# Loads of shell 0 on a second queue, filler matmuls in the waits for shells 1 to 3, and u's halves ahead of g's in a batch's chunk order

### What is the reference?

```python
h = jnp.maximum(_layernorm(x, axis=-1), 0.0)
HW = jnp.einsum('bnf,fo->bno', h, W)
A_norm = jax.nn.relu((A + A.T) * 0.5)
D = jnp.sum(A_norm, axis=1)
D_safe = jnp.where(D > 0, D, 1.0)
d_inv_sqrt = jnp.where(D > 0, D_safe ** (-0.5), 0.0)
DAD = d_inv_sqrt[:, None] * A_norm * d_inv_sqrt[None, :]
L_norm = jnp.eye(N, dtype=H.dtype) - DAD
out = jnp.einsum('nm,bmo->bno', L_norm, HW)
return x + jax.nn.relu(out)
```

### What was edited?

Three of shell 0's five column pieces are issued by ScalarE's queue instead of SyncE's. `PE_ORDER` has more W fillers between shell 0's transposes and a new kind V: fillers that write the PSUM bank of the next use, once it is free. In the loop ScalarE computes both `g_hi` after `u_hi` of the third chunk, VectorE runs `u_lo` of the third chunk ahead of `g_lo`, and TensorE's `times_w` of the first chunk of a batch stands at m = 8 instead of 10. Two of batch 1's `times_w` places move by one m.

```diff
         PE_ORDER = (
-            "W40 T0.0 T0.1 W12 T0.2 T0.3 T0.4 W20 T1.0 W6 T1.1 W6 P0.0 T1.2 P0.1 T1.3 P0.2 C0 M0.0 M0.1 "
-            "T2.0 M1.0 T2.1 P0.3 T2.2 T2.3 C1 M1.1 T3.0 M2.0 T3.1 P1.0 P1.1 T3.2 T3.3 P1.2 C2 P1.3 M2.1 "
+            "W40 T0.0 T0.1 W20 T0.2 T0.3 T0.4 W32 T1.0 W6 T1.1 W6 P0.0 T1.2 P0.1 T1.3 P0.2 C0 M0.0 M0.1 "
+            "V8 T2.0 M1.0 T2.1 P0.3 T2.2 T2.3 V8 C1 M1.1 V7 T3.0 V2 M2.0 T3.1 P1.0 P1.1 T3.2 T3.3 P1.2 "
...
+        def on_scalar_queue(k, j):
+
+            return k == 0 and (j < BPC or HALF <= j < HALF + BPC or j == NB - 1)
...
                 if j == k:
                     j, n = k + 1, n - 1
-                load_col(k, j, n, col_here[k][i])
+                if not on_scalar_queue(k, j):
+                    load_col(k, j, n, col_here[k][i])
...
                 normalize(b + 1, 1, 1 - par)
+                u_lo(c + 2, 2)
                 g_lo(b + 1, 0, 1 - par)
-                u_lo(c + 2, 2)
                 g_lo(b + 1, 1, 1 - par)
                 u_lo(c + 3, 3)
...
         def _(act):
+            for k in range(1):
+                for i, (j, n) in enumerate(blocks_of(k)):
+                    if j == k:
+                        j, n = k + 1, n - 1
+                    if on_scalar_queue(k, j):
+                        nc.scalar.dma_start(col_part(k, j, n).rearrange("p (j c) -> p j c", c=P),
+                                            adj[j * P:(j + n) * P, k * P:(k + 1) * P].rearrange("(j p) c -> p j c", p=P)
+                                            ).then_inc(col_here[k][i], 16)
...
                 for j in range(NCH - 1 if last else NCH):
-                    if ln and j >= NCH - 2:
-                        g_hi(b + 1, j - (NCH - 2), 1 - par)
                     c = NCH * b + j
-
                     relu_out(c - 1, (j - 1) % NCH, 2 * b + (j - 1) // 2)
                     u_hi(c, j)
+                    if ln and j == NCH - 2:
+                        g_hi(b + 1, 0, 1 - par)
+                        g_hi(b + 1, 1, 1 - par)
...
-            def keep_warm(n):
+            def keep_warm(o, n):
...
-                    nc.tensor.matmul(acc[:, 0, 0:P], ident16[:, :], ident16[:, :], start=True, stop=True)
+                    nc.tensor.matmul(o, ident16[:, :], ident16[:, :], start=True, stop=True)
...
                 elif kind == "W":
-                    keep_warm(k)
+                    keep_warm(acc[:, 0, 0:P], k)
+                elif kind == "V":
+                    use = next(u for u in steps[n:] if u[0] in "TCM")
+                    bank_free(pe, *use)
+                    keep_warm(tp[:, bank_of(*use), 0:P], k)
...
-            TAIL = (3, 6, 9, 13)
+            TAIL = (3, 6, 10, 14)
...
-                        if m == (HALF + 2 if j == 0 else HALF) and not (j == 0 and first):
+                        if m == HALF and not (j == 0 and first):
                             times_w(c - 1, (j - 1) % NCH)
```

More of the change, by code:

```diff
@@ L1359, in _ @@
             pe.wait_ge(consts_done, 2)
-            for kind, k, *i in steps:
+            for n, (kind, k, *i) in enumerate(steps):
                 if kind == "T":
```

### Where does the old version spend its time?

The page is one execution under the profiler, slowest core; times in us unless marked ns, Lnnn a source line. Parts: engine busy times, 40 slices in busy tenths (PEclk is TensorE's granted clock), DMA queues, the critical chain, the costliest instruction groups (busy, mean ns, idle before and its releaser), DMA issues.

```text
span 405.1 us, 6921 instructions
## 1 busy us (share of the span) xinstructions
PE 393.9 (97%) x2556; PEld 209.7 (52%) x2556; DVE 165.6 (41%) x569; ACT 135.6 (33%) x328; POOL 109.6 (27%) x122
## 2 busy tenths in 40 slices
PE   6789999999999999999999999999999999999996
PEld 6666676545444444444444444444444444444455
DVE  2989998732058004620165004800364005700002
ACT  1897898587104120311104110401113110411021
POOL 1022255536034110451045102431045104401111
PEclk9989999999999999999999999999999999999999
DMA  8999999901500140012201040014001130010001
GB/s 247 338 338 343 333 261 227 159 3 53 157 0 26 53 129 2 26 54 73 58 8 44 26 129 0 26 52 128 2 26 53 31 99 2 30 50 26 28 26 53
DMA packets 66937, 37.64 MB, mean 93 GB/s; under 512 B 16480, under 2 KB 65120, under 8 KB 66912
## 3 DMA queue, kind: packets, MB, share of 16 engines
q1 hardware_dynamic: 66912, 37.30, 34.0%
HBM read 25.23 MB, written 8.39 MB: 83 GB/s over the span
## 4 chain that ended last, share of the span: by engine, by line
PE 68%; DVE 17%; POOL 5%; ACT 4%; issue 3%; DMA 1%; SPq 0%; POOLq 0%; DVEq 0%; ACTq 0%
PE acc L1319 18%; PE acc L1321 18%; PE acc L1320 18%; DVE stage L929 7%; DVE stats L917 5%; POOL rstd L542 4%; PE tp L1289 3%; PE acc L1431 3%; PE tp L1302 2%; DVE mv L922 2%; PE tp L1326 2%; DMA x<-in_x_dram 1%; ACT stage L1091 1%; PE tp L1327 1%; PE tp L1328 1%
## 5 line engine op out<-in xcount | busy, mean ns | idle before, releaser
L1319 PE MATMUL acc<-mat,g 128*128 128x512 f16 x496 | 188.5, 380 | 0.2 <-DVE g L672 0.2
L1320 PE MATMUL acc<-mat,g 128*128 128x512 f16 x496 | 188.5, 380 | 0.0
L1321 PE MATMUL acc<-mat,g 128*128 128x512 f16 x496 | 188.4, 380 | 0.0
L715 DVE SCALAR_TENSOR_TENSOR stage<-stage,acc 128x512 f16<-128x512 f16 x31 | 21.2, 685 | 181.7 <-ACT stage L1091 181.5
L1321 PEld LDWEIGHTS acc<-mat,g 128*128 128x128 f16 x496 | 48.6, 98 | 58.8 <-issue 0.6
L1319 PEld LDWEIGHTS acc<-mat,g 128*128 128x128 f16 x496 | 48.6, 98 | 52.1 <-issue 0.7
L1320 PEld LDWEIGHTS acc<-mat,g 128*128 128x128 f16 x496 | 48.6, 98 | 51.4 <-issue 0.3
L1224 ACT ACTIVATE stage<-tp,y_out 128x128 f32<-128x128 f32 x124 | 35.4, 369 | 96.3 <-PE tp L1328 93.7
L1091 ACT ACTIVATE stage<-acc 128x512 f16<-128x512 f32 x31 | 18.6, 600 | 71.7 <-PE acc L1321 71.7
L1242 ACT ACTIVATE g<-stage 128x1024 f16<-128x1024 f32 x12 | 12.8, 1068 | 71.8 <-DVE stage L929 71.8
L534 POOL TENSOR_TENSOR stage<-stage 128x512 f32<-128x512 f32 x15 | 21.9, 1457 | 55.3 <-ACT stage L1224 55.3
(11 more groups left out here) (82 smaller groups left out, 357.3 us busy)
## 6 DMA issues: line engine op xcount, KB each, us to landing
out_dram<-stage SPq DMA_DIRECT2D x31, 256.0 KB, 2.3
stage<-in_x_dram SPq DMA_DIRECT2D x8, 512.0 KB, 5.1
mat<-in_adj_dram SPq DMA_DIRECT2D x13, 256.0 KB, 7.6
x<-in_x_dram SPq DMA_DIRECT2D x6, 512.0 KB, 4.8
mat<-in_adj_dram SPq DMA_DIRECT2D x11, 192.0 KB, 7.1
stage<-in_adj_dram SPq DMA_DIRECT2D x3, 512.0 KB, 5.9
stage<-in_adj_dram SPq DMA_DIRECT2D x1, 960.0 KB, 7.1
stage<-in_adj_dram SPq DMA_DIRECT2D x1, 896.0 KB, 9.1
```

The source lines that it names most:

```text
L715: nc.vector.scalar_tensor_tensor(out=u16[:, j % 2, 1], in0=u16[:, j % 2, 0], scalar=U_DOWN, in1=acc[:, j, :], op0=ALU.mult, op1=ALU.subtra ...
L1319: nc.tensor.matmul(acc[:, j, :], g[:, par, m, 0, :], blocks(m, a, b, 0), start=(m == 0), stop=False)
L1320: nc.tensor.matmul(acc[:, j, :], g[:, par, m, 1, :], blocks(m, a, b, 0), start=False, stop=False)
L1321: return nc.tensor.matmul(acc[:, j, :], g[:, par, m, 2, :], blocks(m, a, b, 1), start=False, stop=(m == NB - 1))
```

### How fast was the old version?

| what | before |
| --- | --- |
| time, median of 3 runs | 405.45 us (405.09 to 405.96) |
| profiled execution, its own time | 407.06 us |
| its span | 405.1 us |
| TensorE matmul busy | 393.9 us (97%) |
| TensorE matmul busy from 20 to 25 us | 4.03 of 5 us |
| VectorE busy | 165.6 us (41%) |
| ScalarE busy | 135.6 us (33%) |
| TensorE from 160 to 380 us | busy for 219.0 of 220 us |
| TensorE's waits for u's lo half (L715) | 6 times 0.2 us, 1.2 us in all |
| DMA, first 30 us | 308 GB/s on the mean |

### What was predicted before the run?

From about 30 us TensorE was taken to bound the kernel. Gains of 1.4 (clock), 2.3 (loop) and 0.5 us (start) made 4.2, less 0.9 for waits on VectorE: predicted 402.1 us, range 400.2 to 404.2.

### Faster or slower?

Run time went down by 0.54%.

| kernel | time, median | executions |
| --- | --- | --- |
| before | 405.96 us (405.09 to 407.51) | 7 |
| changed | 403.92 us (403.78 to 404.16) | 7 |

The ratio is 0.9946, with a 95% interval of 0.9926 to 0.9965: 2.0 us faster, where the forecast was 3.35 us less than the 405.45 us known then. The profiled executions differ by more, 405.1 against 402.0 us in span, for a reason that decides the reading of the case: the profiled execution of before took 407.06 us by its own time, above all three that its first median came from, and held the stretch of half clock at 26 to 30 us. The median mixes both kinds, the trace shows one. Of the seven executions of before, two took 407.35 and 407.51 us, the time of the kind with the drop, and the other five 405.09 to 406.20.

What follows compares the result with a forecast made beforehand.

Steps and rivals of the forecast that it cites:

- the start: At 2.3 to 4.5 us, DMA at some 240 GB/s, one piece every 0.5 us: a second queue fills that earlier, gaining 0.5 us.
- the 0.9 us taken off: From 40 to 50 us VectorE was busy for 9.91 us, so an earlier TensorE waits in part: 0.9 us less gain.
- the clock: From 25 to 30 us, granted clock 0.66 loses about 1.7 us; fillers in TensorE's waits recover most, counted as 1.4 us.
- the loop: In six batches, TensorE waits 0.38 us for chunk two's u lo half; u ahead of g closes it, gaining 2.3 us.
- The forecast's own worst case: At the start, column pieces delay first row and x, clock still falls: costs 3 us, ends at 406.2; slower had 0.04.
- The fillers' own cost: In TensorE's waits before the slow stretch, 25 fillers last 1.6 us, mostly inside waits; perhaps 0.3 us is added.

### Why was the prediction right in direction and 1.8 us too low?

The forecast was 402.1 us in a range of 400.2 to 404.2; the kernel took 403.92, inside the range by 0.3 us. Two of the forecast's steps failed, the start and the 0.9 us taken off; a third, the clock, was charged to every execution where only some have it. The main cause of the gain is the loop. With its part alone the kernel took 402.99 us at full clock against 405.83, and 317.2 instead of 319.9 us passed from the first `u_hi` of batch 0 to the end. What the other parts did to an execution at full clock is read along a chain of kernels on one chip: before 405.8; with the loop's part 403.0 (-2.8); with the fillers as well 403.3 (+0.3); with the second queue too, which is the whole change, 403.9 (+0.6).

**The loop, forecast 2.3 us: right, a little small.** The step said that VectorE ran g's lo half (1.21 us) ahead of u's lo half of the third chunk, and that TensorE waited for the latter in `times_w`. A batch took 44.50 us and takes 44.12: 6 x 0.38 = 2.3 us. All three kernels with the old order (before, with the fillers alone, with the second queue alone) have TensorE waiting 6 times for u's lo half, 1.2 us in all; none with the new order does.

The step did not see that ScalarE was late as well. In the trace of before the hi half of the third chunk's u stands here:

```profile
170.70 0.61 ACT L1091 ACTIVATE stage<-acc 128x512 f16<-128x512 f32 x1
```

The chunk ahead of it had its `u_hi` at 156.17, so this one was due 11.03 us later, at 167.20. It came 3.5 us late, because ScalarE stood in `g_hi` and waited for `normalize` until 168.73. VectorE's lo half needs this hi half, which ended at 171.31; with VectorE's order alone changed it could have begun 0.5 us sooner than its 171.81 (an estimate from these rows), and not the "over 1 us" of the forecast. It would have ended at 171.99, and TensorE, which began `times_w` at 172.54 with the 0.38 us of delay in it, came there at about 172.16: by the same estimate VectorE's order alone might have closed the wait, with 0.2 us to spare. With both engines' orders changed it ended 15.17 us after the start of the second chunk's `u_hi` (154.86 to 170.03) instead of 16.32 (156.17 to 172.49), 1.15 us sooner. No run changes the two orders one at a time, nor the place of `times_w` at m = 8, so how the 2.3 us divide among the three is not shown.

The forecast left out batch 1. Behind one of its `times_w` places that moved, before had this wait for ScalarE, which the changed kernel does not have:

```profile
94.56 0.22 PE L1326 MATMUL tp<-w,stage 128*128 128x128 f16 x1 [0.26 <-ACT stage L1224]
```

The way from the first `u_hi` to that of batch 1's second chunk (85.22 to 111.66 before, 84.73 to 110.74 after) became 0.43 us shorter. Together 2.7 us, where the kernel with the loop's part alone gained 2.8.

**The start, forecast -0.5 us: wrong in sign.** The step read 240 GB/s at 2.3 to 4.5 us (the trace of before has 223 in that stretch) beside a piece issued every 0.5 us, and took the pace of issue for the limit. Two queues did not raise the rate: from 3 to 5 us the changed kernel moved 195 GB/s, and the same kernel with its loads on one queue 194. Over all profiled kernels it was 192 to 210 GB/s with one queue and 176 to 195 with two. The windows of the changed kernel and of that one (the last number is GB/s):

```profile
3.00:5.00 2.00, 2.00 (x22) 2.00 (x20) 0.00 (x0) 0.61 (x1) 0.00 (x0) 1.00 0.80 195
```

```profile
3.00:5.00 2.00, 2.00 (x22) 2.00 (x20) 0.00 (x0) 0.00 (x0) 0.00 (x0) 1.00 0.80 194
```

What changed is who is served first. Before, 1472 KB were issued ahead of x's first block (two row halves of 512, column pieces of 192 and 256), and it landed 5.67 us after its issue; after, 1792 KB were in flight or ahead of it (320 KB more, by the pieces moved to the other queue), and it took 7.46 us, though it was issued 0.53 us sooner. At the 355 GB/s that the changed kernel moved from 5 to 10 us, 320 KB are an estimated 0.9 us; the block came 1.26 us later, and the other 0.3 us is not explained. With x issued second in its queue the first product came 1.0 us sooner again. The forecast's own worst case named this, column pieces on the second queue that delay x, and gave it too little weight. The queue cost 0.3 us of the time alone (406.17 against 405.88, which its interval does not tell from nothing) and 0.6 us on top of the loop's part and the fillers (403.94 against 403.31, where the slowest of six is faster than the fastest of the other six). The Trainium skill states in "DMA: Bandwidth & Descriptors", section "Issuing engines are not separate DMA queues", that DMAs started by different engines run on the same 16 DMA engines and interleave, so that a second issuing engine saves only the sequencer's time. These traces agree: 195 against 194 GB/s.

**The clock, forecast -1.4 us: true of the profiled execution, hardly in the median.** The step took the 5 us at a granted clock of 0.66, from 25 to 30 us, for a loss of 1.7 us in every execution. It laid it to 1 us of idle TensorE time between 20 and 25 us and expected fillers in TensorE's waits to remove it for 0.3 us of their own. Yet the kernel with the loop's part alone had the same 4.03 busy microseconds there and kept its clock in the profiled execution. Windows of the profiled execution of before (behind the five engines' busy times stands the granted clock):

```profile
26.00:27.00 1.00, 0.98 (x11) 0.99 (x12) 0.87 (x4) 1.00 (x4) 0.58 (x2) 0.73 1.12 370
27.00:28.00 1.00, 1.00 (x5) 0.58 (x4) 0.91 (x2) 1.00 (x4) 0.26 (x1) 0.50 1.00 372
28.00:29.00 1.00, 1.00 (x3) 0.30 (x2) 1.00 (x2) 0.93 (x2) 0.00 (x0) 0.50 1.00 308
```

0.50 is the lower of TensorE's two levels, 1.2 of 2.4 GHz, and products stood 0.43 us apart instead of 0.22:

```profile
28.61 0.63 PE L1319 MATMUL acc<-mat,g 128*128 128x512 f16 x1
29.04 0.63 PE L1320 MATMUL acc<-mat,g 128*128 128x512 f16 x1
...
30.43 0.38 PE L1319 MATMUL acc<-mat,g 128*128 128x512 f16 x1
30.65 0.38 PE L1320 MATMUL acc<-mat,g 128*128 128x512 f16 x1
```

But the drop is no fixed part of the kernel. In one series of the kernel before, nine of 17 executions had a mean granted clock of 0.996 and a median of 407.31 us, 1.5 more than the others; in another, one of 17 was like that. The forecast charged it in full. The table of before held the warning: the profiled execution's own 407.06 us stood above the highest of the three timed, 405.96. What the fillers seem to bring is steadiness: none of 25 executions of the changed kernel, or of before with fillers, fell below 0.998, nor did the six with the loads put back. They are not the whole of it, though: with x's first block issued second in its queue four of six had a lower clock in spite of the fillers, and with the queue alone none of twelve had.

**The fillers' own cost, forecast 0.3 us: right in size.** The kernel took 0.1 us more with the fillers alone and 0.3 us more on top of the loop's part, both within the spread of single executions. The forecast counted 25 fillers, those of the new kind; the change adds 45 (2601 matmuls on the page of the changed kernel, 2556 before), as the other 20 stand in shell 0's waits.

**The 0.9 us taken off for a busy VectorE: wrong.** The step said that a TensorE that arrives earlier will wait for a VectorE that was busy for 9.91 of the 10 us from 40 to 50. VectorE was busy for 9.92 of the 10 us from 40 to 50 in the changed kernel too, and TensorE for 10.00. The third group of shell 1's products came at 30.43 us before, 29.85 after and 28.77 with the loop's part alone; to the first `u_hi` of batch 0 it was 54.8, 54.9 and 54.9 us. A TensorE that was early at 30 us stayed early: what was gained ahead of it was kept. A neighbour at 99% that still keeps up is no evidence for a wait.

The miss adds up from these: the start 1.1 us (+0.6 for -0.5), clock and fillers 1.7 (+0.3 for -1.4), a kernel before that took about 405.85 at full clock in the later series (405.83 and 405.88) and not 405.45, 0.4; less the 0.9 taken off for nothing and 0.5 more from the loop. That is 1.8 us. So the time lies inside the range partly by luck: errors of 3.2 us one way met errors of 1.4 us the other way, and of those the 0.9 us had no ground in what happened.

### What carries over to other kernels?

Here, moving loads to a second queue moved no more bytes in the same time, as the first already had transfers in flight; it changed the order in which they landed. So look for the one small block that an in-order engine waits for (here 64 KB of x), and count the bytes ahead of it before and after. And before a stretch of the profile is turned into a gain, check that the profiled execution is a typical one: its own time beside the timed ones says so. Work for the next stage (here g of the next batch) belongs behind the value that the bottleneck engine waits for next, when a whole chunk remains for it, and on every engine that makes this value: here ScalarE made the first half of u and VectorE the second, and both had g in front of it. A delay of 0.38 us, removed six times, was worth more than all else here.

### What did the runs show of the hardware?

Whether TensorE's clock fell was not settled by the program alone: executions of one and the same kernel were of both kinds. In two kernels that differ only in the loop, behind this stretch, the same 4.03 busy microseconds of five from 20 to 25 us were followed by a granted clock of 0.66 from 25 to 30 us in the profiled execution of one and of 1.00 in that of the other. The longest wait of TensorE between 19 and 27 us was 0.5 us in the first and 0.6 us in the second. The Trainium skill says in "TensorE: Matmul & The Clock Gate", section "What's actually happening", that the gate's window is free-running, and calls the number of slow matmuls at a kernel's start "run-variable" for that reason. No run here shows the reason. What these runs show is variation of the same kind in the middle of a kernel, with nine of 17 executions of before in one series and one of 17 in another. Which wait makes the drop likely was not settled.
